# Five stage seams of an eight-layer transformer kernel: transfer shapes, load order, variance order, early weight splits, weights in pieces

**Profile.** The page is one execution under the profiler, slowest core; times in us unless marked ns, Lnnn a source line. Parts: engine busy times, 40 slices in busy tenths (PEclk is TensorE's granted clock), DMA queues, the critical chain, the costliest instruction groups (busy, mean ns, idle before and its releaser), DMA issues. The chain is left out here.

```text
span 2776.1 us, 40770 instructions
## 1 busy us (share of the span) xinstructions
PE 2451.1 (88%) x15041; PEld 1558.2 (56%) x15041; DVE 1886.2 (68%) x3196; ACT 1329.5 (48%) x1854; POOL 1058.7 (38%) x673
## 2 busy tenths in 40 slices
PE   6587979949999999999999985769999999999878
PEld 2345858835444444444444423348778778877657
DVE  2324359968888888888888824666866766676443
ACT  0112225511777777777777770334444444444211
POOL 0000017722667676777767670131331232133000
PEclk9697989965999999999999996879999999999989
DMA  9372216788243524364352002010000000000012
GB/s 285 82 178 67 88 39 199 215 174 107 40 63 54 66 40 63 48 78 57 47 70 30 31 27 72 13 51 6 19 24 18 9 21 24 6 18 13 31 44 72
DMA packets 183144, 179.72 MB, mean 65 GB/s; under 512 B 110905, under 2 KB 163240, under 8 KB 179647
## 3 DMA queue, kind: packets, MB, share of 16 engines
q1 hardware_dynamic: 182986, 177.61, 30.4%
HBM read 134.58 MB, written 42.42 MB: 64 GB/s over the span
## 5 line engine op out<-in xcount | busy, mean ns | idle before, releaser
L1279 DVE TENSOR_REDUCE qa_rmax<-qa_pa 128x1 f32<-128x500 f32 x1344 | 823.0, 673 | 142.7 <-PE qa_pa L1181 140.4
L1323 ACT ACTIVATE qa_e<-qa_pb,qa_lnb 125x896 f32<-125x896 f32 x768 | 732.7, 1006 | 231.7 <-PE qa_pb L1213 230.6
L1151 POOL CAST qa_r<-qa_e 125x1792 f16<-125x1792 f32 x384 | 646.7, 1688 | 326.4 <-ACT qa_e L1323 325.0
L1181 PE MATMUL qa_pa<-k_operand,q_operand 48*128 48x500 f32 x1536 | 538.1, 459 | 50.5 <-DMA k_operand<-k_dram 26.9
L1181 PEld LDWEIGHTS qa_pa<-k_operand,q_operand 48*128 48x128 f32 x1536 | 259.4, 196 | 355.5 <-DVE qa_rmax L1279 297.0
L1213 PE MATMUL qa_pb<-q_operand,k_operand 50*125 50x448 f32 x1536 | 401.7, 409 | 4.3 <-ACT qa_e L1323 4.2
L1225 PE MATMUL qa_pv<-qa_e,qa_ones 125*32 125x448 f32 x3072 | 371.3, 555 | 0.9 <-POOL qa_r L1151 0.9
L1647 PE MATMUL ga_ps<-ga_w,ga_ctp 128*125 128x512 f32 x1152 | 298.3, 405 | 11.9 <-DVE ga_ctp L1785 11.9
L1617 POOL TENSOR_TENSOR ga_rstd<-ga_ss,halfneg 125x4 f32<-125x4 f32 x96 | 96.7, 1007 | 513.3 <-DVE ga_ss L1838 511.5
L1647 PEld LDWEIGHTS ga_ps<-ga_w,ga_ctp 128*125 128x125 f32 x1152 | 207.1, 187 | 60.3 <-issue 16.2
L1213 PEld LDWEIGHTS qa_pb<-q_operand,k_operand 50*125 50x125 f32 x1536 | 194.2, 185 | 40.8 <-ACT qa_e L1323 26.1
(11 more groups left out here) (376 smaller groups left out, 3262.1 us busy)
## 6 DMA issues: line engine op xcount, KB each, us to landing
k_operand<-k_dram SPq DMA_DIRECT2D x192, 187.5 KB, 6.8
k_dram<-kv_kT SPq DMA_DIRECT2D x96, 250.0 KB, 3.2
ctxT<-in_ctxT SPq DMA_DIRECT2D x16, 750.0 KB, 17.3
ga_ct<-in_ctxT SPq DMA_DIRECT2D x32, 375.0 KB, 3.2
m0cN<-in_ctx SPq DMA_DIRECT2D x8, 1344.0 KB
m1cN<-in_ctx SPq DMA_DIRECT2D x8, 1344.0 KB
L1w<-in_L1w SPq DMA_DIRECT2D x28, 384.0 KB
v_dram<-kv_kv SPq DMA_DIRECT2D x24, 448.0 KB
```

What stands on the lines that cost most here:

```text
L1151: pool.tensor_copy(r[:, at:at + 4, :], e[:, at:at + 4, :]).then_inc(sem["qa_rounded"], 1)
L1181: last = pe.matmul(pa[:, SLOTS[n % 3], 0:SEG], qop[p:p + PART, hd % QBUF, at:at + 128], kop[p:p + PART, hd % KBUF, u * SEG:(u + 1) * SEG], ...
L1279: dve.tensor_reduce(rmax[:, h // 2 % 2, t, col:col + 1], pa[:, SLOTS[n % 3], 0:SEG], AX.X, ALU.max)\
L1323: act.activation(e[:, at:at + 2, :], pb[0:CH, bank:bank + 2, 0:TQ], ACT.Exp, bias=lnb[0:CH, :])\
```

**Starting point.**

| | us |
|---|---|
| median of 3 runs (2774.64 to 2779.47) | 2776.27 |
| time of the profiled execution | 2777.89 |
| its span | 2776.1 |
| TensorE (PE) busy | 2451.1 (88%) |
| VectorE (DVE) busy | 1886.2 (68%) |
| ScalarE (ACT) busy | 1329.5 (48%) |
| GpSimd (POOL) busy | 1058.7 (38%) |
| mean granted TensorE clock, share of full | 0.929 |
| TensorE's wait for the context rows in layer 2 (3 times) | 4.0 |
| TensorE's wait for the mask in layer 0 | 5.6 |
| TensorE's wait for the gates in layers 1, 3 and 7 | 5.3, 12.4, 11.2 |
| first transposes of tiles 0, 1, 2, 3 in the grouped inputs start at | 1765.03, 1783.75, 1802.47, 1821.19 |

**Task.**

```python
x = x + L0_xattn(layernorm(x), ctx, mask)    # softmax(q @ ctx.T / 16, masked) @ ctx, one head of 256
x = x + L0_ffn(layernorm(x), ...)            # 8 experts of 16, top 2
x = x + L1_xattn(layernorm(x), ctx, mask)    # as the first
x = x + L1_ffn(layernorm(x), ...)            # 16 experts of 176, top 4, and a shared one of 704
x = x + L2_xattn(layernorm(x), ctx, ...)     # 16 heads of 16, q, k, v and probabilities quantised
x = x + L2_ffn(layernorm(x), ...)            # 8 experts of 64, top 2, in bf16
x = x + L3_xattn(layernorm(x), ctx, ...)     # grouped: 16 query heads and 4 key heads of 128
x = x + L3_ffn(layernorm(x), ...)            # 16 experts of 128, top 4, and a shared one of 256

# inside L3_xattn
q, k, v = x @ wq, x @ wk, x @ wv
q, k = rms_norm(q, q_norm_w), rms_norm(k, k_norm_w)
k_ctx, v_ctx = rms_norm(ctx @ wk_ctx, k_norm_w), ctx @ wv_ctx
q, k = q * cos + rotate_half(q) * sin, k * cos + rotate_half(k) * sin
out = softmax(q @ concat(k_ctx, k).T / sqrt(128) + causal) @ concat(v_ctx, v)
return out @ wo
```

**Patch.**

- `LONG` is 120 in place of 112. The 125 partitions of the context rows, of the values that layer 4 stores and of those it loads go in two transfers each, so 112 and 13 become 120 and 5.
- The second part of the transposed context is issued after the mask, inside the attention stage, and not inside the norm ahead of it.
- In the expert stages that are not `low` the hidden products of the first two chunks stand ahead of the gates' transposes; the logits and the transposed gates move to the third bank.
- In the grouped inputs, the variance of tile t+1 stands ahead of the rotation of tile t, and two one-element copies that only carried a signal are gone.
- The weights of the grouped attention and its first piece of context are loaded and split in the stage of the grouped inputs, ahead of its first tile.
- The projection's weights come in four transfers, each with a semaphore of its own.

The diff, cut to its core:

```diff
@@ -89,7 +89,7 @@
 
-LONG = 112
+LONG = 120
 
...
@@ -140,11 +140,6 @@
         block = st.enter_context(nc.Block())
-
-        @block.sync
-        def _(sp):
-            if first:
-                load_context(core, sp, 1)
 
@@ -214,6 +209,8 @@
             sp.dma_start(selF[:, :, :], dram["batch_sel"]).then_inc(sig["mask_loaded"].sem, 16)
+            if first:
+                load_context(core, sp, 1)
             for b in range(B):
@@ -397,8 +394,8 @@
         psy = st.enter_context(nc.psum_tensor(tag + "psy", [128, NT, D], F32))
-        logits = psw[:, 0, 0, 0:NT * ER].rearrange("p (t e) -> p t e", t=NT)
-        gps = psw[0:3 * G, 1, 0, 0:TOK // 2].bitcast(BF16)
+        logits = psw[:, 0, 2, 0:NT * ER].rearrange("p (t e) -> p t e", t=NT)
+        gps = psw[0:3 * G, 1, 2, 0:TOK // 2].bitcast(BF16)
         block = st.enter_context(nc.Block())
@@ -530,17 +527,8 @@
             last.then_inc(sig["ex_logits"].sem, 1)
-            pe.wait_ge(sig["ex_parts"].sem, sig["ex_parts"].at(1))
-            for t in range(NT):
-                last = pe.transpose(gps[:, t * 128:(t + 1) * 128],
-                                    parts[:, t, :, :].rearrange("p n g -> p (n g)"), core.ident_b[:, :])
-            last.then_inc(sig["ex_gatesT"].sem, 1)
-            pe.wait_ge(sig["ex_consts"].sem, sig["ex_consts"].at(2))
-
-            def hidden(c):
+            def hidden_of(c):
                 loaded(pe, c)
-                if c == 0:
-                    pe.wait_ge(sig["ex_gates"].sem, sig["ex_gates"].at(1))
                 if c >= 2:
@@ -554,8 +542,27 @@
                                   start=((k, x, y) == passes[0]), stop=((k, x, y) == passes[-1]))
+
+            def gates_of(c):
+                if c == 0:
+                    pe.wait_ge(sig["ex_gates"].sem, sig["ex_gates"].at(1))
                 pe.matmul(psw[:, c % 2, 2, 0:B * S], rep[:, c % RING, :], tok(gT[:, :]),
                           start=True, stop=True).then_inc(sig["ex_hidden"].sem, 1)
+
+            if not low:
+                for c in range(min(2, chunks)):
+                    hidden_of(c)
+            pe.wait_ge(sig["ex_parts"].sem, sig["ex_parts"].at(1))
+            for t in range(NT):
+                last = pe.transpose(gps[:, t * 128:(t + 1) * 128],
+                                    parts[:, t, :, :].rearrange("p n g -> p (n g)"), core.ident_b[:, :])
+            last.then_inc(sig["ex_gatesT"].sem, 1)
+            pe.wait_ge(sig["ex_consts"].sem, sig["ex_consts"].at(2))
+
+            for c in range(min(2, chunks)):
+                if low:
+                    hidden_of(c)
+                gates_of(c)
 
@@ -566,10 +573,10 @@
 
-            hidden(0)
             for c in range(chunks):
-                if c + 1 < chunks:
-                    hidden(c + 1)
+                if 2 <= c + 1 < chunks:
+                    hidden_of(c + 1)
+                    gates_of(c + 1)
                 down(c)
...
@@ -1392,6 +1401,10 @@
                 sp.dma_start(dst[:, :, :], dram[name]).then_inc(sig["lin_w"].sem, 16)
+            for n, name in enumerate(("L3_wk_ctx", "L3_wv_ctx")):
+                sp.dma_start(w_raw[:, n, :, :], dram[name]).then_inc(raw_loaded.sem, 16)
+            src = dram["ctxT"].rearrange("(k p) (b m) -> b p k m", p=128, b=B)
+            sp.dma_start(core.ga_ct[:, 0, :, :], src[0, :, :, 0:CB * CH]).then_inc(core.ga_ahead["ga_ct0"], 16)
             for t in range(NT):
@@ -1450,6 +1463,8 @@
 
+            act.wait_ge(core.ga_ahead["ga_ct0"], 16)
+            act.activation(core.ga_ctp[:, 0, 0, :, :], core.ga_ct[:, 0, :, :], ACT.Copy).then_inc(core.ga_ahead["ga_ct_hi"], 1)
             square(0)
@@ -1482,14 +1497,26 @@
             dve.wait_ge(sig["gi_tables"].sem, sig["gi_tables"].at(1))
-            for t in range(NT):
+            dve.wait_ge(raw_loaded.sem, raw_loaded.at(32))
+            for n in range(2):
+                link(dve.tensor_copy(core.ga_w[:, 0, n, :, :], w_raw[:, n, :, :]))
+                link(dve.tensor_tensor(core.ga_w[:, 1, n, :, :], w_raw[:, n, :, :], core.ga_w[:, 0, n, :, :], ALU.subtract))
+            dve.wait_ge(core.ga_ahead["ga_ct_hi"], 1)
+            dve.tensor_tensor(core.ga_ctp[:, 0, 1, :, :], core.ga_ct[:, 0, :, :], core.ga_ctp[:, 0, 0, :, :], ALU.subtract)\
+               .then_inc(core.ga_ahead["ga_ct_lo"], 1)
+
+            def variance(t):
                 dve.wait_ge(sig["squared"].sem, sig["squared"].at(t + 1))
                 link(dve.tensor_reduce(var[:, :], sq[:, :, :], AX.X, ALU.add))
-                link(dve.tensor_scalar(var[:, :], var[:, :], 1.0 / HDG, RMS_EPS, ALU.mult, ALU.add))
-                dve.tensor_copy(tmp[:, 0, 0, 0:1], var[:, 0:1]).then_inc(sig["var_ready"].sem, 1)
+                dve.tensor_scalar(var[:, :], var[:, :], 1.0 / HDG, RMS_EPS, ALU.mult, ALU.add)                   .then_inc(sig["var_ready"].sem, 1)
+
+            variance(0)
+            for t in range(NT):
                 dve.wait_ge(sig["rstd_ready"].sem, sig["rstd_ready"].at(t + 1))
...
                                   spread(rstd[:, :], 2, HDG), ALU.mult).then_inc(sig["normed"].sem, 1)
+                if t + 1 < NT:
+                    variance(t + 1)
                 dve.wait_ge(sig["normed"].sem, sig["normed"].at(t + 1))
@@ -1500,9 +1527,9 @@
                 link(ins)
-                dve.tensor_tensor(r[:, :, 0, :], r[:, :, 0, :], tmp[:, :, 0, :], ALU.subtract)
-                link(dve.tensor_tensor(r[:, :, 1, :], r[:, :, 1, :], tmp[:, :, 1, :], ALU.add))
-                dve.tensor_copy(n_[:, 0, 0, 0:1], r[:, 0, 0, 0:1]).then_inc(sig["gi_rotated"].sem, 1)
+                link(dve.tensor_tensor(r[:, :, 0, :], r[:, :, 0, :], tmp[:, :, 0, :], ALU.subtract))
+                dve.tensor_tensor(r[:, :, 1, :], r[:, :, 1, :], tmp[:, :, 1, :], ALU.add).then_inc(sig["gi_rotated"].sem, 1)
+    raw_loaded.close(32)
     steps = NT * (HA // 4)
...
@@ -1587,13 +1611,11 @@
         def _(sp):
-            sp.dma_start(w_raw[0], dram["L3_wk_ctx"]).then_inc(sem["ga_loaded"], 16)
-            sp.dma_start(w_raw[1], dram["L3_wv_ctx"]).then_inc(sem["ga_loaded"], 16)
             sp.dma_start(kw[:, :], dram["L3_k_norm"]).then_inc(sem["ga_loaded"], 16)
...
             def body(b, last_batch):
-                for n in range(4):
+                for n in range(int(isinstance(b, int) and b == 0), 4):
                     wait(sp, "ga_ct_lo", 4 * b + n - 1)
...
@@ -1769,16 +1791,12 @@
         def _(dve):
-            dve.wait_ge(sem["ga_loaded"], 64)
+            dve.wait_ge(sem["ga_loaded"], 32)
             dve.tensor_copy(later[:, :, :], spread(later_f[:, 0:S], 1, UNITS // 2)).then_inc(sem["ga_const"], 1)
             dve.tensor_copy(same[:, :], later_f[:, S:S + PAIR]).then_inc(sem["ga_const"], 1)
-            for n in range(2):
-                dve.tensor_copy(w[:, 0, n, :, :], w_raw[n]).then_inc(sem["ga_const"], 1)
             dve.tensor_scalar(kw[:, :], kw[:, :], HDG ** 0.5, None, ALU.mult).then_inc(sem["ga_const"], 1)
             dve.memset(sq[:, :, :, HDG:HDG + 1], RMS_EPS * HDG).then_inc(sem["ga_const"], 1)
-            dve.wait_ge(sem["ga_const"], 6)
-            for n in range(2):
-                dve.tensor_tensor(w[:, 1, n, :, :], w_raw[n], w[:, 0, n, :, :], ALU.subtract).then_inc(sem["ga_const"], 1)
+            dve.wait_ge(sem["ga_const"], 4)
 
...
@@ -1968,13 +1984,16 @@
         def _(sp):
-            sp.dma_start(wo[:, :, :], dram["L3_wo"]).then_inc(sig["lin_w"].sem, 16)
+            for j in range(4):
+                sp.dma_start(wo[:, j * part:(j + 1) * part, :], dram["L3_wo"][:, j * part:(j + 1) * part, :])\
+                  .then_inc(loaded[j].sem, 16)
 
...
         def _(pe):
-            pe.wait_ge(sig["lin_w"].sem, sig["lin_w"].at(16))
             for t in range(NT):
                 for h in range(HG):
+                    if t == 0 and h % part == 0:
+                        pe.wait_ge(loaded[h // part].sem, loaded[h // part].at(16))
                     for j in range(2):
...
@@ -2066,6 +2087,10 @@
         core.kT = late.enter_context(nc.sbuf_tensor("own_keys", [128, B, KG, S], F32))
+        core.ga_w = late.enter_context(nc.sbuf_tensor("ga_w", [128, 2, 2, KC, KW], F32R))
+        core.ga_ct = late.enter_context(nc.sbuf_tensor("ga_ct", [128, 2, KC, CB * CH], F32))
+        core.ga_ctp = late.enter_context(nc.sbuf_tensor("ga_ctp", [128, 2, 2, KC, CB * CH], F32R))
+        core.ga_ahead = {n: ctx.enter_context(nc.semaphore(n)) for n in ("ga_ct0", "ga_ct1", "ga_ct_hi", "ga_ct_lo")}
         core.wq, core.wk, core.wv = (late_w.enter_context(nc.sbuf_tensor("L3_" + n, [128, KC, m], F32))
```

More of the change, by code:

```diff
@@ L128, in stage_start, with stage_norm @@
     zeroed.close(3)
-def stage_norm(core, first=False):
+def stage_norm(core):
     nc = core.nc
@@ L1384, in stage_grouped_inputs @@
         v = sb("v", [128, NT, KW], F32)
+        w_raw = sb("w_raw", [128, 2, KC, KW], F32)
+        raw_loaded = signal(core, "ex_weights_loaded0")
```

(28 more changed lines are left out.)

**Effect.** Change in run time: +0.81%.

| | us |
|---|---|
| changed kernel, median of 5 runs (2792.75 to 2804.80) | 2798.81 |
| kernel before, median of 5 runs beside it | 2777.46 |
| ratio, with 95% interval | 1.0081 [1.0068, 1.0094] |
| time of the profiled execution, and its span | 2802.85, 2801.1 |

The account below looks back on a forecast made before the run. The prediction held that TensorE carries the kernel, so only its waits at the seams count. Its terms, -6 + 2 - 8.5 - 10.7 - 4.5 + 20, came to about -8, so 2768 us, range 2755 to 2785.

Parts of the forecast that it names:

- Context reads: Layers 0 and 2: a tail of 5 partitions should cost less than one of 13; -6 us, uncertain.
- The rival in the forecast: Context reads: transfers bound by rows per engine, 9 in place of 8; +10 us, near 2784 us; slower had chance 0.20.
- a pause of 2 us: Context reads: a pause of about 2 us, since the second context part now starts after the norm.
- next to no gain from the earlier mask: Layer 0: the 5.6 us wait for the mask is mostly swallowed by the later data waits.
- A loss of 2 us for the value loads of layer 4: Layer 4: its small value loads give back 2 us of the gain from the context reads.
- Grouped inputs: Grouped inputs: VectorE waits for the next tile's late squares, 30 us in place of 18.7 for two tiles; +20 us.
- Early hidden products: Experts: first two hidden products fill the wait for the gates; -3 us in layers 3 and 7, -2.5 in layer 1, together -8.5.
- Weights and context split early: Attention start: weights and first context are ready, so nearly all of 11.9 us of waiting goes; -10.7 us.
- Projection's weights in four: Projection: the first quarter of the weights lands in about half of 9.0 us; -4.5 us.

**Why the prediction was wrong.**

The forecast was 2768 us, 9 faster; the kernel takes 2798.81, 21 us slower. The main cause is two parts of the change, of which the forecast had the first at 20 us and the second as a gain of 6. The variance of the next tile, put ahead of the rotation, costs 31 us in this kernel: with it alone put back the kernel took 2768.21 us, the stage of the grouped inputs 20.6 us less and the attention behind it 12.3 less. The transfers in 120 and 5 partitions cost 18 to 20: with 112 and 13 alone put back it took 2780.96 us, with both 2748.69. All the rest gains 29.

- **Context reads, forecast -6 us, measured +18 to +20: this step failed.** It said that the shape of 112 and 13 must be costly, since 128-partition transfers moved 406 GB/s and these 226, and that a tail of 5 should cost less than one of 13. The first half is an observation, of packets of 6000 bytes against packets of 4096; packets of 4096 bytes in 128-partition loads of weights, with a median of 0.159 us where these have 0.272, bear it out. The second half was an inference about a part that was never seen alone. Layers 0 and 2 lost 11.2 us each, and the reads of layer 2 fell to about 195 GB/s. With 112 and 13 back layer 2 took 73.87 us for 84.13. The layer was already limited by its transfers, so their lower rate came through in full: they took 66.5 us in place of 55.2.
- **The rival in the forecast, a transfer bound by the rows of its most loaded engine (+10 us), had the right sign and half the size.** By the Trainium skill, page DMA: Bandwidth & Descriptors, section on why a DMA increments its semaphore by 16, 120 partitions go to 15 engines and 112 to 16. By that rule, the trace agrees: the DMA share went from 1.05 to 0.98 (15/16 of 1.05, an estimate, is 0.98) and in the changed shape stayed there. The small packets agree too: layer 2 has 248 of 4 bytes with 112 and 13, 176 with 120 and 5, and 248 with 112, 8 and 5, a change of 72, which is eight batches times the difference of 16 + 13 and 15 + 5 engines; 16 packets are left over in each. By the same rule five engines carry 9 rows a batch where the most loaded had 8; were that the whole limit, the share would be near 0.93 (1.05 times 8/9, an estimate). Which engines carried which rows, no trace here shows. Context rows cut in 112, 8 and 5 brought the share back to 1.04 and layer 2 only to 79.18 us, in one execution. An engine without work would account for a part of the loss. That each packet also took longer is seen (median 0.315 us, and 0.294 in three pieces, for 0.272), and why is not settled.
- **The other terms of the transfers.** The forecast had a pause of 2 us from issuing the second context part after the norm, and next to no gain from the earlier mask. In the kernel without the two costly parts, putting that order back changed the time by 0.2 us and layer 0 by 1.3, within its scatter. A loss of 2 us for the value loads of layer 4 did not show; that layer took 0.8 us less.
- **Grouped inputs, forecast +20 us: right, in mechanism and size.** Tile 2 is made only after the transposes of tile 0, so its squares end 18 us after rotation 0, and a VectorE that must reduce them before it rotates tile 1 stands still. The trace has idle time of 14.99 us ahead of that reduction (with the scaling, 2.8 us, that makes the 17.7 us that the forecast had), three tiles' first transposes 30 us apart and the last 12, and the stage 20.1 us longer. Put alone into the kernel before, the variance ahead cost 19.9 us there and 18 in all (2797.57 us).
- **The attention's loop, not in the forecast at all: +9.9 us.** The forecast held that only waits at the seams count, and put the loop at nothing. But for the first piece of context, split ahead, the loop's code did not change. In the profiled execution before, TensorE was granted half clock for 3.4 us in every second batch, three times in all; in the changed one for 6.8 us in six batches and for 3.4 in two more. That happens in both kernels that have the variance ahead and the early weights (788.87 and 788.89 us), not with the variance alone (778.42), not with the early weights alone (776.56). So it needs the variance ahead and something of the rest; the early weights, which take away 11 us of waiting just before the loop, are the nearest, though the kernel with the variance alone lacked the other parts too. By what mechanism is not shown. The slow loop and that of the kernel with the variance put back start alike: 5.2 us after the last transposes, with the clock at full since 1.9 and 1.7 us, and with TensorE busy for 1.46 and 1.45 of the 2 us before the place, 49 us in, where the clock falls in the one and not in the other. Each kernel has one profile, and that of the changed one has the lowest mean clock of its five executions (0.922; the others 0.924 to 0.928), so how often the slow loop comes is open. The medians agree with it: the variance order costs 31 us here and 18 alone.
- **Early hidden products, forecast -8.5 us: -11.3** (2.5, 4.0 and 4.8 in layers 1, 3 and 7). The size was low by a quarter; the down product that now meets half clock (3.78 us) was foreseen.
- **Weights and context split early, -10.7: -11.4. Projection's weights in four, -4.5: -4.4.** Both terms were read from a wait of TensorE that nothing else would have filled.

Of the six terms of the sum three came out within 1 us and two within 3; the sixth, the context reads, was off by 24 to 26 and had the wrong sign. The loop, in no term, added 10. The range (2755 to 2785) was too narrow for these two open ends in one direction: the sign of a term that stretches over some 85 us of context reads, and a loop of 779 us with two speeds.

**What to carry to other kernels.**

An operation put early on an in-order engine must have its input by then: find in the trace when the input is made, and whether making it waits for the very work that was put behind. Change the shape of a transfer only after timing that shape alone, above all where transfers are the limit, since there the rate comes through in full. And of a change in several parts, run the kernel without each: here the same change without two of its parts takes 2748.69 us in place of 2798.81.

**What the runs showed of the hardware.**

- In windows of 8 us in the midst of layer 2 (160 to 192 us) the same bytes moved at 182 to 197 GB/s in 120 and 5 partitions (two traces), at 202 to 234 in 112 and 13 (five), and at 188 to 218 in 112, 8 and 5 (one); transfers of 128 partitions moved 406 in the kernel before. No run here took that gap apart. It is in the packets themselves: one of 4096 bytes had a median of 0.159 us in 128-partition loads, 0.27 in 112 and 13 partitions, 0.29 in 112, 8 and 5, and 0.31 to 0.32 in 120 and 5 (layer 2).
- A long loop can run in one of two rhythms of clock drops and keep it to its end. Nearly unchanged code took 776.3 to 779.0 us in six profiles and 788.9 in two, with about 10 us of half clock within the loop against 48. The batches then came 99.0 us apart in place of 97.2 on average.
